# Six places in place of four for masked products, three for two for their rounded halves, denominators asked for later

## The chip, the cores and the metric

One core of one Trainium2 chip runs the kernel. The metric is the device time of one execution in microseconds; three runs of the kernel before took 454.8, 455.06 and 455.8 us, a median of 455.06.

## What the kernel computes

Input x is 4 x 1024 tokens of 128 channels. An attention part in the frequency domain updates x; then a mixture of 64 experts of 32 hidden channels follows. The change lies in the second, whose reference is, shortened:

```python
router_scores = softmax(xt @ Wr + br)                 # 4096 x 64
fs = mask * router_scores;  fs = fs / (fs.sum(-1, keepdims=True) + 1e-6)
up   = einsum('td,edh->teh', xt, Wup) + bup
gate = einsum('td,edh->teh', xt, Wgate) + bgate
h = silu(up) * gate * fs[:, :, None]
out = einsum('teh,ehd->td', h, Wdown) + fs @ bdown
x = x + gb * out
```

The mask keeps whole groups of tokens per expert; its threshold is known only after a search over all scores. So the kernel computes silu(up) * gate for all tokens first, and multiplies by the masked scores later. The division by the sum of the scores is put off to the end: the kernel sums the masked scores of each token (the denominators) and scales the output rows by their reciprocals.

## The kernel before

The 4096 tokens are cut into chunks of 512 (`CH`), two of which make a pair n (0 to 3). The 2048 hidden channels are 16 tiles k of 128 (`KT`). A unit q = 16n + k is one tile of hidden channels for one pair of chunks; there are 64 (`UNITS`), and each is 128 x 1024 numbers in float32.

Until about 325 us PE makes the up and gate products of each unit (line 1698), ACT adds the bias and applies silu (lines 804 and 807), and POOL multiplies the two (line 592). The first 52 products go to DRAM (`spill`) and are fetched again; the last twelve stay on chip in `stay0`, `stay1`, `stay2` and `held`. DVE sorts and searches for the threshold beside it.

The last stage, which the change touches, runs over the same 64 units in order, on five engines, each with its own list of instructions written out by hand:

- SP fetches unit q into one of eight buffers `back` once DVE has made unit q-8 (`fetch`, line 526).
- DVE (`hidden`, line 1362) multiplies the product by the masked scores, which lie in PSUM (`wide_ps`), into `hid_at(q)`, a ring of four places (`RING`). It waits until the unit four before is no longer needed: until PE has multiplied it, or, for a split unit, until POOL has read it (lines 1370 to 1373). The first two units (line 1376) are partly made by POOL ahead of time. Between units DVE applies the mask to later scores (`keep`, line 1341: a "gated product"), makes their low halves (`keep_low`), copies and inverts the denominators, and adds eight results of the pair before (`results`, line 1358, behind k = 12).
- Even units and units 1 and 3 are multiplied in float32 (line 1752). The 30 odd ones from 5 on (`SPLIT`) are split: ACT rounds them into `hid_hi` (`round_high`, line 852), POOL makes the rest `hid_lo` (line 615), and PE multiplies high and low halves in three products (lines 1746 to 1748). `hid_hi` and `hid_lo` have two places each; ACT and POOL wait until PE has ended the split unit two splits before.
- PE (`serve`, line 1732) adds up a pair in one PSUM bank for each chunk. Behind k = 8 it adds the bias term (lines 1759 and 1760). Behind k = 6 it transposes the output of the pair before (`turn_back`, line 1721: eight transposes, line 1728), which ACT has scaled (`evict`, line 837).
- The denominators of two pairs are made at a time, in n = 1 and n = 3: PE sums masked scores behind k = 1 (line 1768), DVE copies the sums behind k = 3 (line 1394), PE transposes them behind k = 4 (line 1774), and DVE adds 1e-6 and takes the reciprocal behind k = 6 (lines 1397 and 1399, `rden`), after which `den_read` lets ACT put the next scores into PSUM (`into_psum`). `results` needs `rden`.

Every engine works through its list strictly in order, so an instruction that waits holds up all that stand behind it on its engine.

Of the kernel before, what the change touches and what calls it, by code (L numbers as in the profile page):

```python
# [17 lines left out]
F32 = mybir.dt.float32  # L18
# [20 lines left out]
NCH = TOK // CH  # L39
TPC = CH // P  # L40
RING = 4
BACK = 8
NPAIR = NCH // 2
UNITS = NPAIR * KT
# [104 lines left out]
def build(nc, x, cst, sel, bits, cols, rows, wmod, wqkv, wo, tabf, tabi, wr, br, wup, wgate, wdown, bdown, out):  # L149
    with ExitStack() as ctx:  # L150
# [98 lines left out]
        held = put(stage(r_xn), "held", [P, RING, 2, CH])  # L249
        back = put(stage(r_tabi_freq), "back", [P, BACK, 2, CH])  # L250
        hid = put(stage(r_table), "hid", [P, RING, 2, CH])
        stay = [put(stage(r), f"stay{i}", [P, 3, 2, CH]) for i, r in enumerate((r_of, r_yf))]
        s = stage(r_fold)
        stay.append(put(s, "stay2", [P, 2, 2, CH]))
        res = put(s, "res", [P, 2, TPC, D])
# [18 lines left out]
        outt = put(s, "outt", [P, 2, CH])  # L274
        wdown_hi = put(s, "wdown_hi", [P, KT // 2, D], F32R)
        wdown_lo = put(s, "wdown_lo", [P, KT // 2, D], F32R)
        s = stage(r_att)
        wdown_sb = put(s, "wdown_sb", [P, KT, D])
        gate = put(list(s), "gate", [P, 2, 2 * CH])
# [168 lines left out]

        def hid_at(q):

            return hid[:, (q + 2) % RING]

        def flat(view):

# [93 lines left out]
        @block.gpsimd  # L548
        def _(pool):

            def split(i, w, hi, lo):
                pool.wait_ge(raw_loaded[i], 32 if i == 2 else 16)
                nc.gpsimd.tensor_copy(hi, w).then_inc(raw_hi, 1)
                pool.wait_ge(raw_hi, i + 1)
                nc.gpsimd.tensor_tensor(lo, w, hi.bitcast(F32), ALU.subtract).then_inc(raw_lo, 1)

            for i in range(2 * B):
                b, par = i // 2, i % 2
                n = NRE[par]
                pool.wait_ge(k_kept, i + 1)  # L560
                pool.wait_ge(e2_ready, i + 1)
                if i >= 2:
                    pool.wait_ge(qk_sums, i - 1)
                nc.gpsimd.tensor_tensor(prodqk[:, par, 0:n], kf[:, par, 0:n], qf[:, b, par, 0:n],  # L564
                                        ALU.mult).then_inc(prod_ready, 1)

            pool.wait_ge(attn_ready, 1)
            split(0, w_raw[0][:, :, :], wup_hi[:, :, :], wup_lo[:, :, :])
            wait_y(pool, 0)
            nc.gpsimd.tensor_tensor(yf[0:1, 0, :], yf[0:1, 0, :], bol[:, :], ALU.add).then_inc(y_fixed, 1)  # L570
            split(1, w_raw[1][:, :, :], wgate_hi[:, :, :], wgate_lo[:, :, :])

            pool.wait_ge(inv_odd, AH)

            def rest_of_input(n):

                pool.wait_ge(h2_hi, n + 1)
                c = slice(CH * n, CH * (n + 1))
                nc.gpsimd.tensor_tensor(h2lo[:, c], h2t[:, c], h2hi[:, c].bitcast(F32),  # L579
                                        ALU.subtract).then_inc(h2_lo, 1)  # L580

            rest_of_input(0)
            rest_of_input(1)

            for q in range(UNITS):
                pool.wait_ge(silu_ready, 2 * q + 2)
                pool.wait_ge(gate_kept, 2 * q + 2)
                if q >= RING:
                    pool.wait_ge(put_off[q % RING], 16 * min(q // RING, SPILLED // RING))
                if q == SPILLED:  # L590
                    pool.wait_ge(gate_mm, 2 * 3 * KT)
                nc.gpsimd.tensor_tensor(product_at(q).rearrange("p s c -> p (s c)"), silu[:, q % 2], gate[:, q % 2],  # L592
                                        ALU.mult).then_inc(pair_made, 1)
                if q in ROUND_AFTER:
                    rest_of_input(2 + ROUND_AFTER.index(q))
                if q in FIRST_AFTER:
                    i = FIRST_AFTER.index(q)
                    pool.wait_ge(cmp_done, 1)
                    pool.wait_ge(scores_dup, 64)
                    pool.wait_ge(fetched[i], 16)  # L600
                    nc.gpsimd.tensor_tensor(flat(hid_at(i)), flat(back[:, i]), gated[:, 0:2 * CH],
                                            ALU.mult).then_inc(first_made, 1)
                if q == SPILLED - 1:
                    pool.wait_ge(h2_lo, NCH)
                    split(2, bdown_sb[:, :], bdown_hi[:, :], bdown_lo[:, :])

            pool.wait_ge(wdown_high, 1)
            nc.gpsimd.tensor_tensor(wdown_lo[:, :, :], odd_down, wdown_hi[:, :, :].bitcast(F32),
                                    ALU.subtract).then_inc(wdown_low, 1)
            pool.wait_ge(pair_made, UNITS)  # L610
            for j, q in enumerate(SPLIT):
                pool.wait_ge(high_made, j + 1)
                if j >= 2:
                    pool.wait_ge(down_mm, SPLIT[j - 2] + 1)
                nc.gpsimd.tensor_tensor(hid_lo[:, j % 2], hid_at(q), hid_hi[:, j % 2].bitcast(F32),  # L615
                                        ALU.subtract).then_inc(low_made, 1)

        @block.scalar
        def _(act):
# [232 lines left out]
            def round_high(j):  # L852

                act.wait_ge(hid_ready, SPLIT[j] + 1)
                if j == 0:
                    act.wait_ge(pair_made, UNITS)
                if j >= 2:
                    act.wait_ge(down_mm, SPLIT[j - 2] + 1)
                nc.scalar.activation(hid_hi[:, j % 2], hid_at(SPLIT[j]), ACT.Copy).then_inc(high_made, 1)  # L859

            for c in range(2):
                into_psum(c)
# [32 lines left out]
        def _(dve):  # L895
# [466 lines left out]
            def hidden(n):  # L1362

                for k in range(KT):
                    q = n * KT + k
                    if q < SPILLED:
                        dve.wait_ge(fetched[q % BACK], 16 * (q // BACK + 1))
                    elif q == SPILLED:
                        dve.wait_ge(pair_made, UNITS)
                    if q - RING in SPLIT:  # L1370
                        dve.wait_ge(low_made, SPLIT.index(q - RING) + 1)
                    elif q >= RING:
                        dve.wait_ge(down_mm, q - RING + 1)
                    if n == 0 and k < 2:
                        dve.wait_ge(first_made, k + 1)
                        v.scalar_tensor_tensor(out=flat(hid_at(q)), in0=gated[:, 0:2 * CH], scalar=vth[:, 2:3],  # L1376
                                               in1=flat(hid_at(q)), op0=ALU.is_ge,
                                               op1=ALU.mult).then_inc(hid_ready, 1)
                        if k == 1:
                            keep(0)  # L1380
                            keep(1)
                        continue
                    dve.wait_ge(kept_hi_ready, 2 * n + 2)
                    v.tensor_tensor(flat(hid_at(q)), flat(product_in(q)), wide_ps[n % 2][:, :],  # L1384
                                    ALU.mult).then_inc(hid_ready, 1)
                    if n == 0 and k in (5, 6):
                        keep_low(k - 5)
                    if n == 0 and k in (7, 8):
                        keep(k - 5)
                    if n == 0 and k in (12, 13):  # L1390
                        keep_low(k - 10)
                    if n in (1, 3) and k == 3:
                        dve.wait_ge(den_rows, (n + 1) // 2)
                        v.tensor_copy(den_sb[:, :], bank[5][0:NCH, :]).then_inc(den_kept, 1)
                    if n in (1, 3) and k == 6:
                        dve.wait_ge(den_turned, (n + 1) // 2)
                        link(v.tensor_scalar(rden[:, :, :], bank[4][:, 0:TPC * NCH].rearrange(
                            "p (j n) -> p j n", n=NCH), 1e-6, None, ALU.add))
                        link(v.reciprocal(rden[:, :, :], rden[:, :, :]))
                        dve.sem_inc(den_read, 1)  # L1400
                    if n == 1 and k in (10, 11):
                        keep(k - 6)
                    if n == 2 and k in (1, 3):
                        keep_low(4 + k // 2)
                    if n == 2 and k in (5, 7):
                        keep(4 + k // 2)
                    if n == 2 and k in (9, 11):
                        keep_low(2 + k // 2)
                    if n >= 1 and k == 12:
                        results(n - 1, 0)  # L1410
                        results(n - 1, 1)
# [12 lines left out]
        def _(pe):  # L1424
# [307 lines left out]
            def serve(n):  # L1732
# [4 lines left out]
                for k in range(KT):  # L1737
                    q = n * KT + k
                    if q in SPLIT:
# [2 lines left out]
                            pe.wait_ge(wdown_low, 1)  # L1742
                        pe.wait_ge(low_made, j + 1)
                        for s in range(2):
                            hi, lo = hid_hi[:, j % 2, s], hid_lo[:, j % 2, s]
                            mm(into[s], wdown_hi[:, k // 2], hi, start=False, stop=False)  # L1746
                            mm(into[s], wdown_lo[:, k // 2], hi, start=False, stop=False)  # L1747
                            last = mm(into[s], wdown_hi[:, k // 2], lo, start=False, stop=(k == KT - 1))
# [81 lines left out]
```

## Time and profile before

| | us |
|---|---|
| median of three runs | 455.06 |
| profiled execution, its own time | 455.71 |
| span from first to last instruction | 453.9 |
| PE busy | 411.0 (91% of the span) |
| DVE busy | 391.5 (86%) |
| ACT busy | 286.0 (63%) |
| POOL busy | 263.2 (58%) |
| hid products, line 1384, 50 from `back` | 58.9, mean 1217 ns |
| hid_lo, line 615, 30 | 71.1, mean 2379 ns |
| hid_hi, line 859, 30 | 31.8, mean 1059 ns |

The table's busy times are over the whole span, in which several stages with different limits follow one another; what limits the last stage is read from that stage's own rows. A float32 multiplication of 512 columns shows as two matmul instructions in the trace, so an even unit is four instructions, and a split one six. In the timelines a number in brackets is the time in which the engine stood idle before the instruction, and behind the arrow is what ended it; "issue" means that the profile shows no releaser. Matmuls overlap one another in the pipeline, so their times in PE's timeline add up to more than the time that passes; the chain of waits gives each only its own share.

### The profile page before, as it was taken

How to read it: one execution, taken by the hardware profiler on the slowest of the kernel's cores; microseconds unless marked ns; L12 is line 12 of the kernel's file. 1: busy time of each engine (PE TensorE's matmuls, PEld its weight loads, DVE VectorE, ACT ScalarE, POOL GpSimd, SP SyncE). 2: the span in 40 equal slices, each digit the busy share in tenths (PEclk: the TensorE clock that was granted, in tenths of full speed). 3: DMA queues.
4: the chain of work that ended last, by engine and by line, in shares of the span. 5: the costliest groups of instructions: out<-in, count | busy, mean ns of one | idle time of the engine just before them, and what ended most of it. 6: DMA issues, size and time to landing. Idle time of an engine off the chain costs nothing.

```text
span 453.9 us, 5283 instructions
## 1 busy us (share of the span) xinstructions
PE 411.0 (91%) x1632; PEld 283.1 (62%) x1632; DVE 391.5 (86%) x790; ACT 286.0 (63%) x527; POOL 263.2 (58%) x124
## 2 busy tenths in 40 slices
PE   2889998999879999999999997997779989999895
PEld 2564458446658888888888886774435555565553
DVE  5996687589999999999999999989998588896772
ACT  4217754233989999999999998884633333524220
POOL 0000228400028998899889987686837756667562
PEclk9989999999989999999999999899999999999999
DMA  8723000000068444444546787000179878971003
GB/s 253 307 93 132 2 0 2 0 1 0 1 175 243 186 186 186 194 177 189 205 191 249 283 318 279 4 0 1 48 273 301 304 258 251 386 264 46 0 1 92
DMA packets 26222, 69.02 MB, mean 152 GB/s; under 512 B 2769, under 2 KB 11601, under 8 KB 25426
## 3 DMA queue, kind: packets, MB, share of 16 engines
q1 hardware_dynamic: 21696, 66.56, 40.9%
q10 hardware_dynamic: 4498, 2.12, 1.6%
q8 instruction: 13, 0.21, 0.2%
q14 instruction: 15, 0.12, 0.1%
HBM read 37.21 MB, written 29.36 MB: 147 GB/s over the span
## 4 chain that ended last, share of the span: by engine, by line
DVE 50%; PE 29%; issue 11%; POOL 6%; ACT 2%; DMA 1%; SPq 0%; DVEq 0%; POOLq 0%; ACTq 0%
DVE keys_ps L1195 6%; POOL hid_lo L615 6%; DVE keys_ps L1196 5%; PE keys_ps L1752 5%; PE keys_ps L1603 5%; DVE keys L1199 3%; DVE keys L1198 3%; DVE keys_ps L1187 2%; PE keys_ps L1746 2%; PE keys_ps L1469 2%; DVE swapped L1199 2%; DVE keys L1188 2%; DVE swapped L1198 2%; DVE xn L930 2%; PE keys_ps L1747 2%
## 5 line engine op out<-in xcount | busy, mean ns | idle before, releaser
L592 POOL TENSOR_TENSOR held<-silu,gate 128x1024 f32<-128x1024 f32 x56 | 134.7, 2412 | 23.2 <-ACT gate L807 16.3
L804 ACT ACTIVATE silu<-wide_ps,cols_sb 128x512 f32<-128x512 f32 x128 | 88.1, 688 | 16.0 <-PE wide_ps L1688 9.4
L615 POOL TENSOR_TENSOR hid_lo<-hid,hid_hi 128x1024 fp32r<-128x1024 f32 x30 | 71.1, 2379 | 43.7 <-ACT hid_hi L859 43.7
L807 ACT ACTIVATE gate<-wide_ps,cols_sb 128x512 f32<-128x512 f32 x128 | 88.3, 690 | 1.7 <-PE wide_ps L1688 1.2
L859 ACT ACTIVATE hid_hi<-hid 128x1024 fp32r<-128x1024 f32 x30 | 31.8, 1059 | 71.3 <-DVE hid L1384 65.3
L1384 DVE TENSOR_TENSOR hid<-back,wide_ps 128x1024 f32<-128x1024 f32 x50 | 58.9, 1217 | 10.5 <-issue 8.7
L1752 PE MATMUL keys_ps<-hid,wdown_sb 128*128 128x512 f32 x136 | 63.8, 594 | 3.8 <-DVE hid L1376 2.5
L1686 PE MATMUL wide_ps<-h2hi,wup_hi 128*128 128x512 f32 x128 | 52.4, 409 | 3.1 <-ACT silu L804 2.3
L1687 PE MATMUL wide_ps<-h2hi,wgate_lo 128*128 128x512 f32 x128 | 51.4, 401 | 0.0
L1688 PE MATMUL wide_ps<-h2lo,wup_hi 128*128 128x512 f32 x128 | 51.2, 400 | 0.0
L1688 PE MATMUL wide_ps<-h2lo,wgate_hi 128*128 128x512 f32 x128 | 51.1, 399 | 0.0
L1687 PE MATMUL wide_ps<-h2hi,wup_lo 128*128 128x512 f32 x128 | 50.9, 398 | 0.0
L1686 PE MATMUL wide_ps<-h2hi,wgate_hi 128*128 128x512 f32 x128 | 50.8, 397 | 0.0
L1752 PEld LDWEIGHTS keys_ps<-hid,wdown_sb 128*128 128x128 f32 x136 | 25.4, 189 | 25.8 <-issue 18.9
L564 POOL TENSOR_TENSOR prodqk<-kf,qf 128x257 f32<-128x257 f32 (+1 forms) x8 | 5.4, 682 | 55.9 <-ACT kf L702 52.5
L1746 PE MATMUL keys_ps<-hid_hi,wdown_hi 128*128 128x512 f32 x60 | 29.7, 495 | 7.8 <-POOL hid_lo L615 7.7
L579 POOL TENSOR_TENSOR h2lo<-h2t,h2hi 128x512 fp32r<-128x512 f32 x8 | 10.3, 1294 | 44.0 <-ACT h2hi L785 44.0
L1686 PEld LDWEIGHTS wide_ps<-h2hi,wup_hi 128*128 128x128 f32 x128 | 24.6, 192 | 9.4 <-ACT silu L804 2.7
L1688 PEld LDWEIGHTS wide_ps<-h2lo,wup_hi 128*128 128x128 f32 x128 | 24.4, 191 | 6.1
L1687 PEld LDWEIGHTS wide_ps<-h2hi,wgate_lo 128*128 128x128 f32 x128 | 24.3, 190 | 6.1
L1687 PEld LDWEIGHTS wide_ps<-h2hi,wup_lo 128*128 128x128 f32 x128 | 24.5, 192 | 5.5
L1688 PEld LDWEIGHTS wide_ps<-h2lo,wgate_hi 128*128 128x128 f32 x128 | 24.3, 190 | 5.8
(278 smaller groups left out, 836.5 us busy)
## 6 DMA issues: line engine op xcount, KB each, us to landing
spill<-held SPq DMA_DIRECT2D x52, 512.0 KB, 2.6
back<-spill SPq DMA_DIRECT2D x52, 512.0 KB, 4.7
x_sb<-in_x SPq DMA_DIRECT2D x8, 256.0 KB, 5.3
tabi_sb<-in_tabi SPq DMA_DIRECT2D x1, 2048.0 KB, 10.3
gated<-probt SPq DMA_DIRECT2D x4, 512.0 KB, 7.7
out_y<-res ACTq DMA_DIRECT2D x16, 128.0 KB, 2.0
w_raw<-in_wup SPq DMA_DIRECT2D x1, 1024.0 KB, 4.7
w_raw<-in_wgate SPq DMA_DIRECT2D x1, 1024.0 KB, 7.1
```

The costliest lines, as they stand in the source:

```text
L592: nc.gpsimd.tensor_tensor(product_at(q).rearrange("p s c -> p (s c)"), silu[:, q % 2], gate[:, q % 2], ALU.mult).then_inc(pair_made, 1)
L615: nc.gpsimd.tensor_tensor(hid_lo[:, j % 2], hid_at(q), hid_hi[:, j % 2].bitcast(F32), ALU.subtract).then_inc(low_made, 1)
L804: nc.scalar.activation(silu[:, q % 2, cols], bank[4 + s], ACT.Silu, bias=cols_sb[:, V_UP + k:V_UP + k + 1]).then_inc(silu_ready, 1)
L807: nc.scalar.activation(gate[:, q % 2, cols], bank[6 + s], ACT.Identity, bias=cols_sb[:, V_GATE + k:V_GATE + k + 1]).then_inc(gate_kept, 1)
L859: nc.scalar.activation(hid_hi[:, j % 2], hid_at(SPLIT[j]), ACT.Copy).then_inc(high_made, 1)
L1195: v.tensor_tensor(pv[:, :, :, 1, 1], a, b, ALU.min)
L1384: v.tensor_tensor(flat(hid_at(q)), flat(product_in(q)), wide_ps[n % 2][:, :], ALU.mult).then_inc(hid_ready, 1)
L1686: mm(out_, w_hi, m_hi, start=alone, stop=False)
L1687: mm(out_, w_lo, m_hi, start=False, stop=False)
L1688: return mm(out_, w_hi, m_lo, start=False, stop=alone)
L1746: mm(into[s], wdown_hi[:, k // 2], hi, start=False, stop=False)
L1752: last = mm(into[s], wdown_sb[:, k], hid_at(q)[:, s], start=(k == 0), stop=(k == KT - 1))
```

## The change

The ring `hid_at` gets six places (`DEPTH`): the four of `hid` and two more, `hid_more`, one each at the ends of the regions that hold `stay0` and `stay1`. These regions were the inputs of the up and gate products, so DVE waits at q = 2 for the last of those. The ring waits become q - 6. `hid_hi` gets a third place, `high_more`, and ACT waits for the split unit three before; `hid_lo` keeps two. DVE's copy of the denominators moves from behind k = 3 to behind k = 6, the reciprocal from behind k = 6 to behind k = 8. PE's order is unchanged.

```diff
--- before.py
+++ after.py
@@ -39,6 +39,7 @@
 NCH = TOK // CH
 TPC = CH // P
 RING = 4
+DEPTH = 6
 BACK = 8
 NPAIR = NCH // 2
 UNITS = NPAIR * KT
@@ -249,7 +250,11 @@
         held = put(stage(r_xn), "held", [P, RING, 2, CH])
         back = put(stage(r_tabi_freq), "back", [P, BACK, 2, CH])
         hid = put(stage(r_table), "hid", [P, RING, 2, CH])
-        stay = [put(stage(r), f"stay{i}", [P, 3, 2, CH]) for i, r in enumerate((r_of, r_yf))]
+        stay, hid_more = [], []
+        for i, r in enumerate((r_of, r_yf)):
+            s = stage(r)
+            stay.append(put(s, f"stay{i}", [P, 3, 2, CH]))
+            hid_more.append(put(s, f"hid_more{i}", [P, 2, CH]))
         s = stage(r_fold)
         stay.append(put(s, "stay2", [P, 2, 2, CH]))
         res = put(s, "res", [P, 2, TPC, D])
@@ -274,6 +279,7 @@
         outt = put(s, "outt", [P, 2, CH])
         wdown_hi = put(s, "wdown_hi", [P, KT // 2, D], F32R)
         wdown_lo = put(s, "wdown_lo", [P, KT // 2, D], F32R)
+        high_more = put(s, "high_more", [P, 2, CH], F32R)
         s = stage(r_att)
         wdown_sb = put(s, "wdown_sb", [P, KT, D])
         gate = put(list(s), "gate", [P, 2, 2 * CH])
@@ -448,7 +454,12 @@
 
         def hid_at(q):
 
-            return hid[:, (q + 2) % RING]
+            i = (q + 2) % DEPTH
+            return hid[:, i] if i < RING else hid_more[i - RING][:, :, :]
+
+        def high_at(j):
+
+            return hid_hi[:, j % 3] if j % 3 < 2 else high_more[:, :, :]
 
         def flat(view):
 
@@ -612,7 +623,7 @@
                 pool.wait_ge(high_made, j + 1)
                 if j >= 2:
                     pool.wait_ge(down_mm, SPLIT[j - 2] + 1)
-                nc.gpsimd.tensor_tensor(hid_lo[:, j % 2], hid_at(q), hid_hi[:, j % 2].bitcast(F32),
+                nc.gpsimd.tensor_tensor(hid_lo[:, j % 2], hid_at(q), high_at(j).bitcast(F32),
                                         ALU.subtract).then_inc(low_made, 1)
 
         @block.scalar
@@ -854,9 +865,9 @@
                 act.wait_ge(hid_ready, SPLIT[j] + 1)
                 if j == 0:
                     act.wait_ge(pair_made, UNITS)
-                if j >= 2:
-                    act.wait_ge(down_mm, SPLIT[j - 2] + 1)
-                nc.scalar.activation(hid_hi[:, j % 2], hid_at(SPLIT[j]), ACT.Copy).then_inc(high_made, 1)
+                if j >= 3:
+                    act.wait_ge(down_mm, SPLIT[j - 3] + 1)
+                nc.scalar.activation(high_at(j), hid_at(SPLIT[j]), ACT.Copy).then_inc(high_made, 1)
 
             for c in range(2):
                 into_psum(c)
@@ -1367,10 +1378,12 @@
                         dve.wait_ge(fetched[q % BACK], 16 * (q // BACK + 1))
                     elif q == SPILLED:
                         dve.wait_ge(pair_made, UNITS)
-                    if q - RING in SPLIT:
-                        dve.wait_ge(low_made, SPLIT.index(q - RING) + 1)
-                    elif q >= RING:
-                        dve.wait_ge(down_mm, q - RING + 1)
+                    if q == 2:
+                        dve.wait_ge(gate_mm, 2 * UNITS)
+                    if q - DEPTH in SPLIT:
+                        dve.wait_ge(low_made, SPLIT.index(q - DEPTH) + 1)
+                    elif q >= DEPTH:
+                        dve.wait_ge(down_mm, q - DEPTH + 1)
                     if n == 0 and k < 2:
                         dve.wait_ge(first_made, k + 1)
                         v.scalar_tensor_tensor(out=flat(hid_at(q)), in0=gated[:, 0:2 * CH], scalar=vth[:, 2:3],
@@ -1389,10 +1402,10 @@
                         keep(k - 5)
                     if n == 0 and k in (12, 13):
                         keep_low(k - 10)
-                    if n in (1, 3) and k == 3:
+                    if n in (1, 3) and k == 6:
                         dve.wait_ge(den_rows, (n + 1) // 2)
                         v.tensor_copy(den_sb[:, :], bank[5][0:NCH, :]).then_inc(den_kept, 1)
-                    if n in (1, 3) and k == 6:
+                    if n in (1, 3) and k == 8:
                         dve.wait_ge(den_turned, (n + 1) // 2)
                         link(v.tensor_scalar(rden[:, :, :], bank[4][:, 0:TPC * NCH].rearrange(
                             "p (j n) -> p j n", n=NCH), 1e-6, None, ALU.add))
@@ -1742,7 +1755,7 @@
                             pe.wait_ge(wdown_low, 1)
                         pe.wait_ge(low_made, j + 1)
                         for s in range(2):
-                            hi, lo = hid_hi[:, j % 2, s], hid_lo[:, j % 2, s]
+                            hi, lo = high_at(j)[:, s], hid_lo[:, j % 2, s]
                             mm(into[s], wdown_hi[:, k // 2], hi, start=False, stop=False)
                             mm(into[s], wdown_lo[:, k // 2], hi, start=False, stop=False)
                             last = mm(into[s], wdown_hi[:, k // 2], lo, start=False, stop=(k == KT - 1))
```

## Rows read from the trace of the kernel before

**Rows 1.** Windows: stretch, its length, busy us of each engine, clock, DMA share, GB/s.
```profile
342.50:366.82 24.32, 24.32 (x82) 14.29 (x82) 17.22 (x16) 9.54 (x11) 15.28 (x7) 1.00 0.85 283
390.00:400.00 10.00, 10.00 (x35) 5.79 (x34) 9.62 (x11) 5.90 (x8) 7.13 (x3) 1.00 1.01 379
```

**Rows 2.** Chain of waits, last stage: start us, us, what.
```profile
399.90 0.87 PE keys_ps L1728 x8
400.77 0.23 PE keys_ps L1746
...
402.17 1.72 PE keys_ps L1752 x4
403.89 0.23 PE keys_ps L1759
...
404.81 0.24 PE keys_ps L1746
```

**Rows 3.** PE's timeline: start us, us, line, instructions, [idle before <-releaser].
```profile
323.53 0.40 PE L1688 MATMUL wide_ps<-h2lo,wgate_hi 128*128 128x512 f32 x1
...
338.69 0.47 PE L1746 MATMUL keys_ps<-hid_hi,wdown_hi 128*128 128x512 f32 x1 [1.66 <-POOL hid_lo L615]
...
357.45 1.88 PE L1752 MATMUL keys_ps<-hid,wdown_sb 128*128 128x512 f32 x4
...
368.20 0.50 PE L1746 MATMUL keys_ps<-hid_hi,wdown_hi 128*128 128x512 f32 x1 [1.37 <-POOL hid_lo L615]
...
372.51 0.50 PE L1746 MATMUL keys_ps<-hid_hi,wdown_hi 128*128 128x512 f32 x1
...
384.00 0.50 PE L1746 MATMUL keys_ps<-hid_hi,wdown_hi 128*128 128x512 f32 x1 [0.97 <-POOL hid_lo L615]
...
427.32 0.51 PE L1746 MATMUL keys_ps<-hid_hi,wdown_hi 128*128 128x512 f32 x1 [1.36 <-POOL hid_lo L615]
...
443.04 0.50 PE L1746 MATMUL keys_ps<-hid_hi,wdown_hi 128*128 128x512 f32 x1 [0.90 <-POOL hid_lo L615]
```

**Rows 4.** DVE's timeline, the same columns.
```profile
330.34 4.62 DVE L1384 TENSOR_TENSOR hid<-back,wide_ps 128x1024 f32<-128x1024 f32 x4 [0.73 <-ACT kept L827]
...
345.98 1.22 DVE L1384 TENSOR_TENSOR hid<-back,wide_ps 128x1024 f32<-128x1024 f32 x1 [1.22 <-issue]
...
361.70 0.68 DVE L1394 COPY den_sb<-wide_ps 8x512 f32<-8x512 f32 x1 [3.10 <-PE wide_ps L1768]
...
366.86 0.19 DVE L1397 TENSOR_SCALAR rden<-wide_ps 128x32 f32<-128x32 f32 x1 [1.10 <-PE wide_ps L1774]
...
367.68 3.48 DVE L1384 TENSOR_TENSOR hid<-back,wide_ps 128x1024 f32<-128x1024 f32 x3 [0.24 <-DVE rden L1399]
...
372.80 0.75 DVE L1341 SCALAR_TENSOR_TENSOR wide_ps<-gated,vth,wide_ps 128x512 f32<-128x512 f32 x1
...
375.98 1.22 DVE L1384 TENSOR_TENSOR hid<-back,wide_ps 128x1024 f32<-128x1024 f32 x1 [0.65 <-issue]
377.12 2.15 DVE L1358 SCALAR_TENSOR_TENSOR res<-keys_ps,rden,x_sb 128x128 f32<-128x128 f32 x8
379.19 3.48 DVE L1384 TENSOR_TENSOR hid<-back,wide_ps 128x1024 f32<-128x1024 f32 x3
```

**Rows 5.** Timelines of ACT and of POOL behind DVE's 379.19.
```profile
380.44 1.06 ACT L859 ACTIVATE hid_hi<-hid 128x1024 fp32r<-128x1024 f32 x1 [4.68 <-DVE hid L1384]
...
381.57 4.71 POOL L615 TENSOR_TENSOR hid_lo<-hid,hid_hi 128x1024 fp32r<-128x1024 f32 x2 [3.34 <-ACT hid_hi L859]
```

**Rows 6.** Waits of ACT and of SP's queue, 330 to 454: total us, times, longest.
```profile
ACT hid_hi L859 <- PE keys_ps L1748: 6.0, 3, 2.0
...
SPq L532 <- DVE hid L1384: 59.9, 42, 4.6
```

**Rows 7.** The fetches at line 532, 325 to 403: first and last issue, landing.
```profile
L532 SPq DMA_DIRECT2D back<-spill x44: 319/320/320, 325.1 to 402.4; - x44
...
DMA to landing us min/median/max: 3.1/4.7/6.7
```

## The prediction

> **What bounds the kernel now.** I read the busy times by stretch first, then PE's timeline, then DVE's, ACT's and POOL's around each hole in PE's. The change touches only the last stage, from 325 us on: 64 units q of down products, where DVE makes hid(q), ACT and POOL split every odd unit from 5 on into hid_hi and hid_lo, and PE multiplies. Between 342.5 and 366.82 us PE is busy for all 24.32 us at full granted clock, DVE for 17.22, POOL for 15.28 [rows 1]: PE is the bound there. Its own prices on the chain [rows 2]: an even unit 1.72 us, a split one 1.40 (400.77 to 402.17), eight transposes 0.87, the bias behind k = 8 0.92 (403.89 to 404.81); two units are 3.12.
>
> The holes are what a deeper ring could close. A matmul after a wait ends 0.50 us after its start, one that runs on only 0.23 us after the end of its forerunner, so a hole of x costs x + 0.27. In [rows 3], without those at the start:
> - q21 starts at 368.20, after an idle 1.37 us: 1.64. Its twin q53 at 427.32, idle 1.36: 1.63.
> - q29 at 384.00, idle 0.97: 1.24; q61 at 443.04, 0.90: 1.17. There are three of the kind; q45's is 0.96: 1.23.
> - q23 at 372.51 comes after eight transposes with 0.07 us lost on top of the refill, 0.33; its twin q55 about 0.30; four smaller ones by the same reading, 0.2 together.
>
> Sum: 1.64 + 1.63 + 1.24 + 1.23 + 1.17 + 0.33 + 0.30 + 0.20 = 7.7 us.
>
> Who makes these holes: hid_lo releases PE each time [rows 3], and hid_lo waits for hid_hi, which waits for DVE's product. DVE was late for two reasons. First, at 361.70 it stands 3.10 us in front of the copy of the denominators, until PE has summed them behind q17, and q20 and q21 queue behind that copy [rows 4]. Second, with four places q28 can't start before PE has ended q24 (375.98), and the eight results (2.07 us, 377.12 to 379.19) then stand between q28 and q29 [rows 4]. From q29's start it is 1.25 us to hid_hi, 1.13 more to hid_lo and 2.43 more to PE [rows 4, 5]. Counted from the end of q24 at 375.89: 0.09 + 1.14 + 2.07 + 1.25 + 1.13 + 2.43 = 8.11 us, while PE itself has bias 0.92 + 1.40 + 1.72 + 1.40 + 1.72 = 7.16 us of work. The difference, 0.95, is the hole seen (0.97). So I trust this way of counting.
>
> **The change, part by part.**
>
> *Six places.* q now waits for q-6. Where PE is the bound DVE can be 3.1 us earlier. For q45, counted from the end of q38: ring wait and product 1.2, results 2.07, then 1.25 to hid_hi; POOL must also see PE end q41 (0.87 + 1.40 + 1.72 + 0.92 + 1.40 = 6.31). hid_lo is there 6.4 + 2.4 = 8.8 us after q38; PE asks for it after 11.2. Slack 2.4 where there was a hole.
>
> *The start.* Up to 344.8 us DVE works without ring waits (0.73 us idle at 330.34; the first ring wait is the 1.22 us at 345.98 [rows 4]); PE's holes before 342.5 (the largest 1.66 at 338.69 [rows 3]) are DVE's own pace and the latency of the first two splits, and stay. I count nothing here.
>
> *Three rounded values.* ACT now waits for the split three back. Three waits of about 2.0 us, 6.0 in all, go [rows 6]. That alone moves no end: POOL still has two places for hid_lo and its wait for the split two back; 1.72 + 1.40 + 1.72 = 4.84 us of PE's work stand between that release and the next use, and POOL needs 2.38 [rows 5]. Bound from below 0, from above the one or two tenths in the small holes; I take 0 beyond them.
>
> *Denominators later.* The copy goes from behind q19 to behind q22, the reciprocal from behind q22 to behind q24. PE still sums behind q17 (the copy could start at 361.70) and turns behind q20 (rden could start at 366.86 [rows 4]). So DVE makes q20, q21 and q22 by 360.6 (q16 ends at 357.45 + 1.88 = 359.33 [rows 3], plus ring wait and product), waits 1.1 us at the copy, makes q23 and q24 by 364.6, and waits 2.2 us at rden. q21, made by 359 in place of 364.6, is split long before PE is free for it at 366.83 (368.20 less the hole). q25 then starts at 367.68 as before q23 did. With two gated products behind q26 and q27 (372.80 is the first [rows 4]; a product and a gated one behind it take 1.14 + 0.65, so 3.6 to 3.7 us from q26's start) DVE reaches q28 at 372.5, the results at 373.6, q29 at 375.7; hid_lo is there at 375.7 + 4.81 = 380.5. PE, without its hole, has from 366.83 on q21 1.40, q22 1.72, transposes 0.87, q23 1.40, q24 1.72, bias 0.92 and q25 to q28 6.24, and asks at 381.1. Slack 0.6 us, the tightest place. In n = 3 there are no gated products and the same count leaves 2.0. Queued behind the copy and rden on DVE are all later products, and ACT's two copies of gated into PSUM (they wait for den_read, set at 367.5 as now); they are done at 368.1 and 370.5, and DVE asks at 370.0 and 371.7.
>
> *The added wait.* q2 waits for the last up/gate product, which ends at 323.93, while DVE reaches q2 at 330.34 [rows 3, 4]: nothing, with 6.4 us to spare; the whole DVE queue stands behind it, and would lose a microsecond for each that PE came later than that. The instruction itself is one semaphore wait; between 0 and the 0.09 us that a released product takes to start [rows 4, 5]; I take 0.
>
> *The fetches.* SP issues fetch(q) when DVE has made q-8; 42 of 44 waited for DVE [rows 6], and they landed after 3.1 to 6.7 us [rows 7]. A DVE that is two units ahead frees them earlier too; eight buffers at 1.14 us each are 9 us. From 390 to 400 us DMA moved 379 GB/s [rows 1], 1.38 us for 512 KB, against PE's 1.56 per unit. I take 0.
>
> Net: 7.7, less 0.2 for new small refills = 7.5 us. The profiled execution took 455.71 us (span 453.9); so 448.2. The median of the three is 0.65 lower: **447.6 us** (my walk to q61 itself gives 7.4).
>
> **Rivals.**
>
> *B, the results still make holes.* If DVE doesn't win back its lead after rden, the three holes of 1.24, 1.23 and 1.17 stay: 447.6 + 3.6 = 451.2; only the first of them, 448.8. For it: DVE has 0.6 us to spare at q29, and in n = 2 about 25 us of work per 26.8 us of PE. Against: 2.4 and 2.0 us at q45 and q61.
>
> *C, the transfers become the bound.* The 44 fetches were issued from 325.1 to 402.4 us [rows 7], one per 1.80 us. Were that all DMA can do, the gain of n = 1 and n = 2 would be given back before the last fetch and only q53, q55 and q61 would gain: 3.1 us, 452.0. Against it: DVE released them, not DMA, and the 379 GB/s. The Trainium skill (SBUF — State Buffer, A bandwidth-pool intuition that's wrong) puts HBM to a core at about 358 GB/s; as an estimate from that page, 1.46 us per fetch, still under PE's pace, but nearer to it than the row's 1.38; no run here shows a steady ceiling.
>
> *D, the lead is not used.* Six places are there, but DVE stands at the copy and at rden as long as before and PE's holes only move to other units: 455. For it: DVE's idle time there stays about 3.3 us (4.2 before). Against: by then it has made three units more.
>
> *E, slower.* PE's transposes behind q20 now wait for a copy that stands behind q22. If DVE is only one unit ahead, PE stops there. It decides at q21: before, PE had it at 368.20, so its product had started 4.81 us earlier, at 363.4. If it starts later than that in both passes, the change is a loss. At one unit ahead, q21 starts when PE ends q19, about 364.7 (366.83 less the small transposes, 0.4, and q20), and PE has it at 369.5: 2.7 idle, 2.95 us lost in place of 1.64, twice, with all else as before: 455.06 + 2.6 = 457.7. What would put DVE there is a late fetch or a DVE that never gains a lead; against it, my count has q21 made by 359, over 4 us before that point.
>
> **How the numbers follow.** Forecast 0.68, its own range 446.6 to 449.0; B 0.14; C 0.07; D 0.05; E 0.06. Low 446.6, since the holes themselves are at most 7.7 and the three runs spread by 1.0; high 452.4, which takes in B and C. 0.2% is 0.9 us, about what a measurement here tells from no change. Faster: forecast, B and C, less a little for smaller gains, 0.87; same 0.06; slower 0.07.
>
> **What would show it.** PE without an idle row over 0.3 us from 342.5 us to the last product; ACT no longer waiting for PE at hid_hi; the copy starting near 361.7 and rden near 366.9 as before, but with q22 and q24 ahead of them; q29's hid_lo done near 380.5; the first ring wait of DVE only near q17; SP's fetches still released by DVE. The prediction is wrong if products wait for a fetch, if L1384 or L615 take longer than their 1.2 and 2.4 us, or if holes of an equal size stand elsewhere.

## The result and the profile after

The changed kernel took 448.23 us, median of four runs (447.58 to 448.56), against 455.43 for the kernel before in the same comparison (454.8 to 455.8): a ratio of 0.9846, 95% interval 0.9831 to 0.9861. That is 7.2 us less; 7.5 were forecast. The profiled execution took 448.56 us with a span of 446.7 (before: 455.71 and 453.9).

All of the gain lies in the last stage. From PE's first product in it to the end of its last one 115.43 us pass (325.20 to 440.63), before 122.68 (325.13 to 447.81): 7.25 us. Two windows show what became of PE's holes, each from q7's first product to the end of the last. The first is the kernel before, the second the changed one; columns as in [rows 1].

```profile
342.50:447.81 105.31, 99.62 (x342) 59.87 (x342) 78.35 (x94) 37.99 (x44) 66.38 (x28) 1.00 0.57 194
```

```profile
342.60:440.63 98.03, 98.03 (x342) 60.49 (x342) 77.87 (x94) 38.15 (x44) 66.58 (x28) 1.00 0.58 209
```

Before, PE is busy for 99.62 of 105.31 us; after, for all of 98.03. The busy times of DVE, ACT and POOL hardly differ, and PE has 342 instructions in both: no work was removed, only PE's waiting. The idle 5.69 us of the first window are less than the gain, because in the refill behind a hole PE counts as busy: its busy time fell by another 1.59 us.

The changed kernel's PE timeline answers [rows 3] (its split products are line 1759, the plain ones 1765):

```profile
338.79 0.47 PE L1759 MATMUL keys_ps<-hid_hi,wdown_hi 128*128 128x512 f32 x1 [1.65 <-POOL hid_lo L626]
...
342.60 0.51 PE L1759 MATMUL keys_ps<-hid_hi,wdown_hi 128*128 128x512 f32 x1 [0.46 <-POOL hid_lo L626]
...
366.43 0.41 PE L1787 MATMUL wide_ps<-cst_sb,den_sb 8*128 8x8 f32 x4
366.77 0.50 PE L1759 MATMUL keys_ps<-high_more,wdown_hi 128*128 128x512 f32 x1
...
370.76 0.48 PE L1759 MATMUL keys_ps<-hid_hi,wdown_hi 128*128 128x512 f32 x1
...
379.37 1.88 PE L1765 MATMUL keys_ps<-hid,wdown_sb 128*128 128x512 f32 x4
380.68 0.80 PE L1759 MATMUL keys_ps<-hid_hi,wdown_hi 128*128 128x512 f32 x1
```

The two holes at the start are as before, 1.65 and 0.46 us. q21 starts at 366.77 behind the small transposes, where [rows 3] had 1.37 us idle; q23 at 370.76 without the 0.07; q29 at 380.68 runs on behind q28, where there was 0.97. The same holds for q45, q53 and q61: after 342.60 no idle row stands in front of any product.

DVE's timeline of the changed kernel answers [rows 4]:

```profile
350.99 4.61 DVE L1397 TENSOR_TENSOR hid<-back,wide_ps 128x1024 f32<-128x1024 f32 x4
356.34 2.35 DVE L1397 TENSOR_TENSOR hid_more<-back,wide_ps 128x1024 f32<-128x1024 f32 x2 [0.74 <-issue]
359.45 1.22 DVE L1397 TENSOR_TENSOR hid<-back,wide_ps 128x1024 f32<-128x1024 f32 x1 [0.76 <-issue]
361.71 0.68 DVE L1407 COPY den_sb<-wide_ps 8x512 f32<-8x512 f32 x1 [1.04 <-PE wide_ps L1781]
362.32 2.38 DVE L1397 TENSOR_TENSOR hid<-back,wide_ps 128x1024 f32<-128x1024 f32 x2
366.88 0.19 DVE L1410 TENSOR_SCALAR rden<-wide_ps 128x32 f32<-128x32 f32 x1 [2.17 <-PE wide_ps L1787]
...
367.70 1.22 DVE L1397 TENSOR_TENSOR hid<-back,wide_ps 128x1024 f32<-128x1024 f32 x1 [0.24 <-POOL hid_lo L626]
...
372.41 1.22 DVE L1397 TENSOR_TENSOR hid<-back,wide_ps 128x1024 f32<-128x1024 f32 x1
373.54 2.16 DVE L1369 SCALAR_TENSOR_TENSOR res<-keys_ps,rden,x_sb 128x128 f32<-128x128 f32 x8
375.61 3.48 DVE L1397 TENSOR_TENSOR hid<-back,wide_ps 128x1024 f32<-128x1024 f32 x3
```

The copy starts at 361.71 and the reciprocal's first step at 366.88, as before; but in front of the copy stand now q20 and q21 (356.34) and q22 (359.45), in front of rden q23 and q24 (362.32). q28 is at 372.41, the results at 373.54, q29 at 375.61. ACT and POOL behind q29 answer [rows 5]:

```profile
376.86 1.06 ACT L870 ACTIVATE hid_hi<-hid 128x1024 fp32r<-128x1024 f32 x1 [3.93 <-DVE hid L1397]
```

```profile
378.00 4.76 POOL L626 TENSOR_TENSOR hid_lo<-hid,hid_hi 128x1024 fp32r<-128x1024 f32 x2 [2.61 <-ACT hid_hi L870]
```

hid_lo of q29 is made first of the two, at 378.00 + 2.38 = 380.38; PE ends q28 at 379.37 + 1.88 = 381.25. So hid_lo is there 0.87 us before PE has ended the unit in front: that is the slack. Last, the waits of SP's queue and the fetches (line 543 now), which answer [rows 6 and 7]:

```profile
SPq L543 <- DVE hid L1397: 36.4, 28, 3.9
SPq L543 <- DVE hid_more L1397: 17.6, 14, 3.0
```

```profile
L543 SPq DMA_DIRECT2D back<-spill x44: 319/319/320, 325.1 to 396.6; - x44
...
DMA to landing us min/median/max: 3.2/5.5/7.3
```

Again 42 of 44 fetches waited for DVE, and no product of DVE waited for a fetch. They were issued from 325.1 to 396.6 us, one per 1.66 us in place of 1.80, and took longer to land: median 5.5 us in place of 4.7, at most 7.3 in place of 6.7.

### The profile page after: what moved, and what is told of

It reads as the page before. It is cut to its first block, busy times and chain, and to the rows that moved or that the text cites. A ratio compares the mean times of both kernels' runs of the same rounds, so it can differ in the third digit from the quotient of the medians.

```text
span 446.7 us, 5282 instructions
## 1 busy us (share of the span) xinstructions
PE 409.1 (92%) x1632; PEld 283.1 (63%) x1632; DVE 391.0 (88%) x790; ACT 285.8 (64%) x527; POOL 263.5 (59%) x124
## 4 chain that ended last, share of the span: by engine, by line
DVE 56%; PE 34%; issue 5%; DMA 1%; ACT 1%; POOL 1%; SPq 0%; DVEq 0%; ACTq 0%; POOLq 0%
PE keys_ps L1765 11%; DVE keys_ps L1206 6%; DVE keys_ps L1207 5%; PE keys_ps L1616 5%; DVE keys L1210 3%; DVE keys L1209 3%; PE keys_ps L1759 3%; PE keys_ps L1761 3%; PE keys_ps L1760 3%; DVE keys_ps L1198 2%; DVE swapped L1210 2%; DVE keys L1199 2%; DVE swapped L1209 2%; PE keys_ps L1482 2%; DVE xn L941 2%
## 5 line engine op out<-in xcount | busy, mean ns | idle before, releaser
L626 POOL TENSOR_TENSOR hid_lo<-hid,hid_hi 128x1024 fp32r<-128x1024 f32 x20 | 47.6, 2382 | 24.4 <-ACT hid_hi L870 14.7
L1765 PE MATMUL keys_ps<-hid,wdown_sb 128*128 128x512 f32 x88 | 41.5, 594 | 2.5 <-DVE hid L1389 2.5
L870 ACT ACTIVATE hid_hi<-hid 128x1024 fp32r<-128x1024 f32 x20 | 21.2, 1060 | 35.2 <-DVE hid L1397 35.2
L1397 DVE TENSOR_TENSOR hid<-back,wide_ps 128x1024 f32<-128x1024 f32 x32 | 37.7, 1217 | 2.1 <-issue 1.7
L626 POOL TENSOR_TENSOR hid_lo<-hid_more,high_more 128x1024 fp32r<-128x1024 f32 x10 | 23.8, 2378 | 10.6 <-ACT high_more L870 6.1
L1699 PEld LDWEIGHTS wide_ps<-h2hi,wgate_hi 128*128 128x128 f32 x128 | 24.3, 190 | 6.1
```

The costliest lines, as they stand in the source:

```text
L626: nc.gpsimd.tensor_tensor(hid_lo[:, j % 2], hid_at(q), high_at(j).bitcast(F32), ALU.subtract).then_inc(low_made, 1)
L1699: mm(out_, w_hi, m_hi, start=alone, stop=False)
L1765: last = mm(into[s], wdown_sb[:, k], hid_at(q)[:, s], start=(k == 0), stop=(k == KT - 1))
```

## The experiments

The theory: two separate delays of DVE made PE's holes, the copy that waited in front of q20 (holes at q21 and q53) and the results behind a ring of four (holes at q29, q45 and q61); each part of the change closes its own. The rivals: the ring does it all; the denominators do nothing or harm without the ring; the third rounded value has a share. Times are medians of the runs of each kernel, ratios against the kernel before on the same chip. Beside them stands the stage's length in the trace, PE's first product to the end of its last (122.68 us before, 115.43 changed). It is the sharper measure: the changed kernel run a second time gave 115.44.

### Six places alone

The edit against the changed kernel takes back the third rounded value and the places of the copy and of the reciprocal.

```diff
-            return hid_hi[:, j % 3] if j % 3 < 2 else high_more[:, :, :]
+            return hid_hi[:, j % 2]
...
-                if j >= 3:
-                    act.wait_ge(down_mm, SPLIT[j - 3] + 1)
+                if j >= 2:
+                    act.wait_ge(down_mm, SPLIT[j - 2] + 1)
...
-                    if n in (1, 3) and k == 6:
+                    if n in (1, 3) and k == 3:
...
-                    if n in (1, 3) and k == 8:
+                    if n in (1, 3) and k == 6:
```

> Six places in the ring, but two rounded values and the denominators asked for where they were before. My theory: the ring closes the three holes behind the results (q29, q45, q61: 1.24, 1.23 and 1.17 us) and nothing at q21 and q53, since the copy of the denominators still stands in front of q20 and starts at 361.7 whatever the ring holds. So 3.6 to 3.9 us faster than before, about 451.6, ratio 0.992, with PE idle about 1.4 us before q21 and q53 as before. Rival, that the ring alone carries the whole gain: 448.2, ratio 0.9845, and no hole at q21. Rival, that the ring does nothing unless the denominators move too: 455.4.

451.11 us, ratio 0.9897 (0.9867 to 0.9926); stage 118.85 us, 3.83 less than before. PE's and DVE's timelines:

```profile
367.17 0.50 PE L1759 MATMUL keys_ps<-hid_hi,wdown_hi 128*128 128x512 f32 x1 [1.37 <-POOL hid_lo L626]
...
423.74 0.50 PE L1759 MATMUL keys_ps<-hid_hi,wdown_hi 128*128 128x512 f32 x1 [1.37 <-POOL hid_lo L626]
```

```profile
360.67 0.68 DVE L1407 COPY den_sb<-wide_ps 8x512 f32<-8x512 f32 x1 [6.09 <-PE wide_ps L1781]
```

The holes at q21 and q53 are there in full, 1.37 us each, and the three behind the results are gone; with them went 0.2 us of small ones (at q13, q15 and q35 units took 0.03 to 0.08 us longer before). The second fence shows why six places don't help q21: DVE was so far ahead that it stood idle for 6.09 us in front of the copy. The deeper ring turned DVE's lead into waiting, at the same place as before.

### The denominators alone

Here the edit is against the kernel before: the copy, then the reciprocal.

```diff
-                    if n in (1, 3) and k == 3:
+                    if n in (1, 3) and k == 6:
...
-                    if n in (1, 3) and k == 6:
+                    if n in (1, 3) and k == 8:
```

> The kernel before with only the two denominator steps moved (copy behind q22, reciprocal behind q24); four places, two rounded values. My theory: the holes at q21 and q53 go (1.64 and 1.63) and the 0.3 us at q23 and q55 with them, the three behind the results stay (0.97, 0.96, 0.90 idle). So 3.9 us faster than before, about 451.5, ratio 0.9915. Rival, slower: with four places q22 comes too late for the copy, and PE stops at its small transposes behind q20: 455 or more. Rival, that the ring carries the whole gain: 455.4, ratio 1.0.

452.07 us, ratio 0.9915 (0.9887 to 0.9943); stage 119.32 us, 3.36 less than before; 3.9 were expected. PE's holes, DVE at the copy, and PE's small transposes behind q20:

```profile
382.37 0.50 PE L1746 MATMUL keys_ps<-hid_hi,wdown_hi 128*128 128x512 f32 x1 [0.97 <-POOL hid_lo L615]
...
410.41 0.50 PE L1746 MATMUL keys_ps<-hid_hi,wdown_hi 128*128 128x512 f32 x1 [0.96 <-POOL hid_lo L615]
...
439.76 0.51 PE L1746 MATMUL keys_ps<-hid_hi,wdown_hi 128*128 128x512 f32 x1 [0.90 <-POOL hid_lo L615]
```

```profile
364.74 0.67 DVE L1394 COPY den_sb<-wide_ps 8x512 f32<-8x512 f32 x1
```

```profile
366.56 0.41 PE L1774 MATMUL wide_ps<-cst_sb,den_sb 8*128 8x8 f32 x4
```

The other half: q21 and q53 are closed, and 0.97, 0.96 and 0.90 us stand behind the results as in [rows 3]. With four places the copy starts at 364.74 in place of 361.71, without a wait of its own, and ends at 365.41, while PE's transposes start at 366.56 behind q20, without idle time: rival E's mechanism has 1.1 us to spare even so. The two parts, 3.83 and 3.36, make 7.19 of the 7.25 us: they add.

### Two rounded values

```diff
-            return hid_hi[:, j % 3] if j % 3 < 2 else high_more[:, :, :]
+            return hid_hi[:, j % 2]
...
-                if j >= 3:
-                    act.wait_ge(down_mm, SPLIT[j - 3] + 1)
+                if j >= 2:
+                    act.wait_ge(down_mm, SPLIT[j - 2] + 1)
```

> The changed kernel with two rounded values in place of three. My theory: no difference to the changed kernel, 448.2, ratio 0.9845 within 0.2%, since hid_lo keeps two places and PE has 4.84 us of work between the release and the next use, against 1.13 + 2.43 = 3.6 for ACT's and POOL's steps; ACT waits for PE more often, PE never for it. Rival, that ACT's wait for the split two back makes new holes: each hole over 0.3 us, 449.5 or more.

448.28 us, ratio 0.9829 (0.9797 to 0.9861); stage 115.36 us. No difference, though ACT's waits changed most of all:

```profile
ACT hid_hi L870 <- PE keys_ps L1761: 45.4, 23, 3.0
```

45.4 us of waiting for PE in 23 places, where the changed kernel has none, and PE has no hole from it. The third place is worth no time here, but it does change the slack. At q45, first in the changed kernel, then in this one, stand POOL's hid_lo and PE's product of q44, the unit in front:

```profile
403.25 2.38 POOL L626 TENSOR_TENSOR hid_lo<-hid_more,high_more 128x1024 fp32r<-128x1024 f32 x1 [1.65 <-PE keys_ps L1761]
```

```profile
406.05 1.88 PE L1765 MATMUL keys_ps<-hid_more,wdown_sb 128*128 128x512 f32 x4
```

```profile
404.48 2.40 POOL L626 TENSOR_TENSOR hid_lo<-hid_more,hid_hi 128x1024 fp32r<-128x1024 f32 x1 [1.63 <-ACT hid_hi L870]
```

```profile
406.19 1.88 PE L1765 MATMUL keys_ps<-hid_more,wdown_sb 128*128 128x512 f32 x4
```

With three values hid_lo is done 2.30 us before PE has ended q44 (405.63 against 407.93), with two 1.19 us (406.88 against 408.07). A margin that is left either way shows in no time.

### Five places

```diff
-DEPTH = 6
+DEPTH = 5
```

> The changed kernel with five places in place of six. My theory: the fifth place is enough. Counted from the end of q39, hid_lo of q45 is there after 8.1 us and PE asks for it after 8.9; q21 is made at 361 and PE wants it split at 366.8. So 448.2, ratio 0.9845 within 0.2%, DVE waiting for the ring more often. Rival, that every place counts in proportion: half of the ring's 3.6 us lost, 450.

447.96 us, ratio 0.9838 (0.9794 to 0.9883); stage 115.44 us. The fifth place is enough; the rival that each place counts in proportion falls. Here too it is slack that goes: at q45 1.06 us are left of the 2.30.

### q29 later by three copies

```diff
+                    if n == 1 and k == 12:
+                        for _ in range(3):
+                            link(v.tensor_copy(den_sb[:, :], bank[7][0:NCH, :]))
```

> The changed kernel with three extra copies of 8 x 512 numbers on DVE between the results and q29 (they write to a tile that nothing reads any more). They take about 0.7 us each, 2.1 in all. My theory: in the changed kernel hid_lo of q29 is ready at 380.38 and PE is free for it at 381.25, a slack of 0.87; so a hole of 1.25 us opens, 1.5 with the refill: 449.7, and nothing is lost later. If the slack is much larger than the trace says, or DVE's time is not what decides there: no difference, 448.2.

448.95 us, ratio 0.9862 (0.9846 to 0.9877); stage 117.02 us, 1.59 more than the changed kernel. DVE's three copies, and PE's one new hole:

```profile
374.08 2.10 DVE L1427 COPY den_sb<-wide_ps 8x512 f32<-8x512 f32 x3
```

```profile
381.03 0.50 PE L1762 MATMUL keys_ps<-hid_hi,wdown_hi 128*128 128x512 f32 x1 [1.32 <-POOL hid_lo L626]
```

2.10 us of copies less 0.87 of slack should leave 1.23; the hole is 1.32, and with its refill 1.59. So DVE's time between the results and q29 decides at that place once the slack is spent, and the slack read from the trace is right to a tenth. By the medians the step is only 0.7 us where 1.5 were expected, and the two ratios' intervals (the changed kernel's is 0.9831 to 0.9861) overlap: the times alone show no step, the trace does.

### The start: masked scores later, splitting from q7, both

What is left of PE's holes lies before 342.6 us. The first edit puts DVE's small work behind q7 to q10, the second begins the splitting two units later:

```diff
-                    if n == 0 and k in (5, 6):
-                        keep_low(k - 5)
-                    if n == 0 and k in (7, 8):
-                        keep(k - 5)
+                    if n == 0 and k in (7, 8):
+                        keep_low(k - 7)
+                    if n == 0 and k in (9, 10):
+                        keep(k - 7)
...
-SPLIT = tuple(q for q in range(5, UNITS) if q % 2 == 1)
+SPLIT = tuple(q for q in range(7, UNITS) if q % 2 == 1)
```

The first alone:

> The changed kernel with DVE's two low halves of masked scores behind q7 and q8 in place of q5 and q6, and its next two gated products behind q9 and q10 in place of q7 and q8. My theory: q7's product starts 1.4 us earlier, POOL becomes the limit there and the hole of 0.46 us at q7 (0.73 with the refill) goes: 447.5. Rival: DVE's work is only put off and comes back as a hole later: 448.2.

447.67 us, ratio 0.9833 (0.9816 to 0.985); stage 114.72 us, 0.71 less than the changed kernel, and the hole at q7 is gone, as expected. By the medians alone it can't be told from the changed kernel.

The second alone:

> The changed kernel with the splitting beginning at q7 in place of q5 (q5 in plain float32). My theory: PE's hole of 1.65 us at q5 goes, but hid_lo of q7 is ready at the same 342.5 as now, so it only moves to q7: no difference, 448.2. Rival, that PE's idle time in front of q5 is what counts: 1.9 us less and 0.3 more for the plain unit, 446.6.

449.12 us, ratio 0.9859 (0.9833 to 0.9885); stage 117.10 us, 1.67 more. This expectation failed in the profiled execution, on the side of a loss; by the medians no difference is shown. PE's timeline at q7, and two windows around it:

```profile
342.82 0.66 PE L1759 MATMUL keys_ps<-hid_hi,wdown_hi 128*128 128x512 f32 x1 [2.17 <-POOL hid_lo L626]
343.28 0.63 PE L1760 MATMUL keys_ps<-hid_hi,wdown_lo 128*128 128x512 f32 x1
343.71 0.63 PE L1761 MATMUL keys_ps<-hid_lo,wdown_hi 128*128 128x512 f32 x1
```

```profile
338.00:342.90 4.90, 2.73 (x8) 0.97 (x7) 4.90 (x6) 1.25 (x2) 2.35 (x1) 1.00 0.91 333
342.90:346.30 3.40, 3.40 (x8) 2.30 (x9) 3.37 (x4) 2.68 (x4) 2.46 (x2) 0.50 0.93 270
```

The hole did move to q7, and grew to 2.17 us. But right behind it the granted clock falls to 0.50, the lower level of 1.2 GHz, for 3.4 us: products start 0.43 us apart (343.28 to 343.71) in place of 0.23. The eight of that window, 0.2 us more each, make up 1.6 of the 1.67. In the changed kernel, with 1.65 and 0.46 us in two holes, no such drop stands there. The profile is of one execution, the slowest of four: two took 448.2 to 448.4 us, two 449.9 to 450.3, so the drop may not come in each. The stage ahead has a like case in the kernel before:

```profile
283.30 0.50 PE L1686 MATMUL wide_ps<-h2hi,wup_hi 128*128 128x512 f32 x1 [2.28 <-ACT silu L804]
```

Behind it the clock is 0.50 from 284.4 to 287.8. In the changed kernel's profile that hole is 1.56 us long, and the clock stays up.

Both together:

> Both of these. My theory: hid_lo of q7 is ready 1.6 us earlier, since q7's product starts 1.4 us earlier and POOL is free for it: PE starts q7 at about 341.0 in place of 342.6, and the rest follows: 446.6 to 446.9. Rival, that the two parts add as they stand alone: 447.5 (the first alone).

447.16 us, ratio 0.9823 (0.9806 to 0.9841); stage 114.18 us, 1.25 less. q7 starts 15.86 us behind PE's first product in place of 17.40, 1.54 sooner, nearly the 1.6; but from there to the end it takes 98.32 us in place of 98.03, and that 0.29 was not foreseen: it is a refill at q11, whose first product starts (348.79) as q10 ends and takes 0.50 us. The median lies 0.3 us above the range that was expected. With a smaller hole of 0.49 us at q7 the clock stayed up. A second time, beside the changed kernel:

> The kernel with DVE's masked scores put off and the splitting from q7 once more. In its trace the last stage took 114.18 us from PE's first product to its last, against 115.43 in the changed kernel. My theory: 1.25 us less than the changed kernel, ratio about 0.9820 to the kernel before. Rival, that the difference is noise of one execution: 0.9845.

447.06 us, ratio 0.9815 (0.9799 to 0.983), against 448.14 and 0.9843 (0.983 to 0.9857) for the changed kernel in the same rounds.

> The changed kernel once more, so that the three beside it are compared with it on the same chip in the same rounds: ratio 0.984 to 0.985 to the kernel before.

### The start: DVE and POOL apart

```diff
-                        if k == 1:
+                        if k == 0:
                             keep(0)
                             keep(1)
...
             pool.wait_ge(wdown_high, 1)
+            pool.wait_ge(hid_ready, 2)
             nc.gpsimd.tensor_tensor(wdown_lo[:, :, :], odd_down, wdown_hi[:, :, :].bitcast(F32),
```

> The changed kernel with only its first microseconds put in another order: DVE makes the first two gated products between q0 and q1 in place of behind q1, and POOL waits for q1 before it makes the low half of the down weights. In the traces q1's product takes 3.39 us beside POOL's last product of the stage before, against 1.28 for q0. My theory: the two stand in each other's way because both read two tiles from SBUF; q1 then starts as POOL ends, takes 1.3 us, and q2 and all behind it start 1.9 us earlier: 446.3, ratio 0.980. Rival, that the long one is not POOL's doing: q1 still takes 3.4 us and nothing is won, 448.2. Rival, that PE's start was not set by DVE: 448.2 with q2 earlier.

445.80 us, ratio 0.9795 (0.9779 to 0.9811); stage 113.29 us, 2.14 less than the changed kernel. DVE's and POOL's timelines, first of the changed kernel, then of this one (its lines are one further down):

```profile
323.77 4.58 DVE L1389 SCALAR_TENSOR_TENSOR hid<-gated,vth,hid 128x1024 f32<-128x1024 f32 x2
...
330.44 2.35 DVE L1397 TENSOR_TENSOR hid_more<-back,wide_ps 128x1024 f32<-128x1024 f32 x2 [0.76 <-ACT kept L838]
```

```profile
324.83 2.44 POOL L603 TENSOR_TENSOR held<-silu,gate 128x1024 f32<-128x1024 f32 x1 [1.11 <-ACT silu L815]
327.23 3.37 POOL L619 TENSOR_TENSOR wdown_lo<-wdown_sb,wdown_hi 128x1024 fp32r<-128x1024 f32 x1
```

```profile
322.89 1.28 DVE L1390 SCALAR_TENSOR_TENSOR hid<-gated,vth,hid 128x1024 f32<-128x1024 f32 x1
324.55 1.41 DVE L1353 SCALAR_TENSOR_TENSOR wide_ps<-gated,vth,wide_ps 128x512 f32<-128x512 f32 x2 [0.38 <-ACT wide_ps L847]
325.87 1.60 DVE L1390 SCALAR_TENSOR_TENSOR hid<-gated,vth,hid 128x1024 f32<-128x1024 f32 x1
```

```profile
323.95 2.44 POOL L603 TENSOR_TENSOR held<-silu,gate 128x1024 f32<-128x1024 f32 x1 [1.11 <-ACT silu L816]
327.62 2.39 POOL L620 TENSOR_TENSOR wdown_lo<-wdown_sb,wdown_hi 128x1024 fp32r<-128x1024 f32 x1 [1.23 <-DVE hid L1390]
```

In the changed kernel q0 and q1 take 4.58 us together and POOL's work on the down weights 3.37. Moved apart, q1 takes 1.60 (its first half microsecond lies beside POOL's product, which ends at 326.39) and POOL's step 2.39. So they did hold each other up, though the two edits were not run one by one. DVE reaches q2 at 327.40, 4.51 us behind q0's start in place of 6.67. Of these 2.16 us q1's product gives 1.78 (it took 3.38 of the 4.58); the other 0.38 is a shorter wait for ACT (0.38 in place of 0.76), which was not foreseen. Products that read one tile from PSUM show none of it: 1.22 us each in [rows 4], beside POOL or not. This agrees with the Trainium skill (SBUF — State Buffer, SBUF: two separate sides), by which VectorE with two SBUF inputs and GpSimd share a pair of ports that one of them holds for a whole instruction; the case shows the two durations, not the ports.

### All of the start

The three edits together.

> All of it: the changed kernel with the masked scores put off, the splitting from q7 and the new order at the start. My theory: the two gains stand in one chain behind one another and add, 1.25 + 1.9: 445.1, ratio 0.977. Rival: they overlap, and it is no faster than the better one alone, 446.3.

445.08 us, ratio 0.9781 (0.9767 to 0.9794), in the same rounds in which the changed kernel had 0.9843 (0.983 to 0.9857): faster than both kernels of the case. Stage 111.97 us, 3.46 less; 1.25 + 1.9 = 3.15 were expected, and with the 2.14 that the start alone gave the two parts make 3.39: they add. PE's only idle rows before its last product:

```profile
323.85 1.96 PE L1766 MATMUL keys_ps<-hid,wdown_sb 128*128 128x512 f32 x4 [1.21 <-DVE hid L1390]
327.06 1.98 PE L1766 MATMUL keys_ps<-hid,wdown_sb 128*128 128x512 f32 x4 [1.26 <-DVE hid L1390]
```

## Why the prediction was right, and which terms missed

- **PE as the bound, the holes as the price.** Held: PE is busy for all of 342.60 to 440.63 us, and the stage lost 7.25 us.
- **The size of the holes.** 7.7 us were counted, 7.25 came. The term that was mis-sized is the refill of 0.27 us at q21 and q53. The count took it as lost to the hole. But in the changed kernel q21, without idle time, still takes 0.50 us behind the small transposes (366.43 + 0.41 = 366.84; its first product ends at 367.27, 0.43 later and not 0.23). So 0.2 of each stays: 1.64 and 1.63 were 1.43. Less these 0.4 the sum is 7.3. The flat 0.2 us that was taken off for new small refills made good half of it, without having named the place; that is luck. The same mistake stands in the 3.9 us expected of the denominators alone (3.36), and makes 0.4 of the 0.54 that were missing.
- **Six places.** Held: the three holes went, and the slack at q45, forecast as 2.4 us, is 2.30. The first ring wait of DVE was forecast near q17 and comes at q20 (356.34): DVE took three units more to fill the ring. Nothing hung on it. That all of six were needed was not claimed; five do.
- **Three rounded values at nothing.** Held, and shown by taking the third away; what it adds is slack.
- **Denominators.** Each step held within 0.2 us: 1.04 us in front of the copy (1.1), 2.17 in front of rden (2.2), q28 at 372.41 (372.5), q29 at 375.61 (375.7), its low half at 380.38 (380.5), PE's call at 381.25 (381.1). So the slack at q29 is 0.87 us (0.6).
- **The added wait and the start.** No wait at q2 but the 0.76 us for ACT (330.44), as before.
- **The fetches.** Still released by DVE. Rival C falls: 1.66 us per fetch is under the 1.80 at which it put the limit, and a longer landing cost nothing.
- **B** falls in the changed kernel: no hole behind the results. It shows what the slack of 0.87 us is worth in the run with three copies more. **D** is what six places alone do to q21. **E** needed q21 later than before; even with four places its mechanism didn't bite.

By its total the forecast was 0.3 us too far (7.5 for 7.2), less than the runs' spread. Its time of 447.6 us lies 0.6 below the measured 448.23, and the other 0.37 is where it counted from: a median of 455.06, while beside the changed kernel the one before took 455.43.

## What to carry to other kernels

A deeper ring helped only where the engine that fills it was held back by the ring; a wait for something else in the filling engine's list has to be moved by itself, or the lead turns into idle time in front of it. To price it, count from the release to the bound engine's call along both chains: the difference is the hole, and the slack that is left tells what else may be put on that engine. Where holes remain, look at the granted clock behind each before two short ones are made into a longer one: in one execution here that cost 1.67 us. And look for instructions that take far longer than their like, as q1 did, and ask what ran beside them.

## What the runs showed of the hardware

- A hole of 2.17 us in front of PE was followed by 3.4 us at half of the clock, and so was one of 2.28 us in the kernel before (283.30); holes of 1.65, 1.56 and 0.46 us in the changed kernel were not. The edit that was to be neutral lost 1.67 us in its profiled execution, 1.6 of it in those 3.4 us.
- In the stages before, granted clock differs from execution to execution: in the changed kernel's profile it is 0.5 from 126.3 to 136.5 us, in that of before only from 130.8 to 134.2 there, and again from 284.4 to 287.8. The start of the last stage lay between 323.66 and 327.78 us in kernels that are the same up to there, while the stage itself came out within 0.1 us in those that end alike. So small edits are better compared by the stage than by the span.
- A VectorE product of two SBUF tiles took 1.28 us where it began ahead of POOL's and 3.38 behind its start, and POOL's next step 3.37 in place of 2.39; products with one input in PSUM took 1.20 to 1.22 throughout.
